# Linear attention between two layers: weights split inside the ternary layer, one stage for the features of 16 tiles, one for output and routing

## The diff under test

The weights of the linear attention are loaded and split inside the ternary layer, one quarter of a matrix a tile. The features of all 16 tiles run in one stage, with the biases prepared at its start in the memory of `U`, and with the weights of 14 experts converted in it. Output and routing of all 16 tiles run in one stage, with a tile's routing steps five to seven steps behind its first one; the last two experts and half of the shared expert are converted in pieces in it, and the copy to `xT3` goes from VectorE to ScalarE. Some buffers are merged (`k1`, `k_`, `v_`, `n1` and `n2` are gone, `kT` lies in `xT3`). One region at the bottom of SBUF, `m.arena`, holds in turn the ternary weights, QT, the weights of the linear attention and those of the shared expert. The diff is cut to its core.

```diff
-        t_fc = f.sb("t_fc", [P, NO, D], F16)
-        t_proj = f.sb("t_proj", [P, NP_, FF], F16)
+        t_fc = m.arena[:, 0:NO * D].rearrange("p (n k) -> p n k", k=D)
+        t_proj = m.arena[:, NO * D:NO * D + NP_ * FF].rearrange("p (n k) -> p n k", k=FF)
...
+        raw = [f.sb(f"raw{u}", [P, D], F32) for u in range(4)]
+        raw_in = [f.sem(f"raw_in{u}") for u in range(4)]
+        w1h_done, w1l_done = f.sems("w1h_done w1l_done")
...
+                def next_layer(t):
+                    i, k = divmod(t, KC)
+                    after(sp, w1l_done, t - 3)
+                    w = d["L1_attn_" + ("Wqk", "Wv", "Wu", "Wo")[i]]
+                    sp.dma_start(raw[t % 4][:, :], w[k * P:(k + 1) * P, :]).then_inc(raw_in[t % 4], 16)
+
+                unrolled(NT, [(0, next_layer), (3, xt), (5, ht(0)), (5, ht(1))])
...
+                def next_high(t):
+                    i, k = divmod(t, KC)
+                    act.wait_ge(raw_in[t % 4], 16 * (t // 4 + 1))
+                    act.activation(m.w1[:, i, 0, k, :], raw[t % 4][:, :], ACT.Copy, scale=WS).then_inc(w1h_done, 1)
+
+                unrolled(NT, [(4, gelu(0, 1, 2, 3)), (5, hhi), (4, square), (2, xhi), (4, h_norm), (1, next_high)])
...
+                def next_low(t):
+                    i, k = divmod(t, KC)
+                    dve.wait_ge(w1h_done, t + 1)
+                    dve.scalar_tensor_tensor(m.w1[:, i, 1, k, :], raw[t % 4][:, :], WS, m.w1[:, i, 0, k, :],
+                                             ALU.mult, ALU.subtract).then_inc(w1l_done, 1)
+
+                unrolled(NT, [(5, h_clip), (8, norm), (4, h_mean), (7, residual), (5, hlo), (4, h_var), (0, x_stats), (2, xlo), (1, x_norm), (1, next_low)])
...
-LIN_EXPERTS = 7
+LIN_EXPERTS = 14
...
-def linear_weights(nc, m, d):
...
+def biased(pe, m, out, i, xT):
+
+    for k in range(KC):
+        for n, (a, b) in enumerate(((0, 0), (0, 1), (1, 0))):
+            pe.matmul(out, xT[:, a, k, :], m.w1[:, i, b, k, :], start=(k == 0 and n == 0), stop=False)
+    return pe.matmul(out, m.ones_row[:, :], m.bias[:, i, :], start=False, stop=True)
...
-def linear_features(nc, m, d, b):
+def linear_features(nc, m, d):
...
+        brow = m.U[0:LO_ROW + 1, NT - 4:NT, :]
...
+        split = ExpertSplit(f, m, d, 6, 0, LIN_EXPERTS, 0)
...
                 sp.wait_ge(b_zero, 1)
                 for i, n in enumerate(("bqk", "bv", "bu", "bo")):
                     for row in (0, LO_ROW):
                         sp.dma_start(brow[row:row + 1, i, :], d[f"L1_attn_{n}"][None, :]).then_inc(b_in, 16)
+                split.transfers(sp)
                 for i, n in enumerate(("ln_g", "ln_b")):
                     sp.dma_start(m.ln_gb[:, i, :], d[f"L1_attn_{n}"][None, :].to_broadcast([P, D])).then_inc(m.gb_in, 16)
-
...
+                    if t == 0:
+                        pe.wait_ge(ones_done, 1)
+                        pe.wait_ge(bl_done, 1)
...
-                run_tiles(pe, TB, [(1, xt), (2, z), (3, kv)])
+                unrolled(NT, [(1, xt), (2, z), (3, kv)])
...
+                def biases(t):
+                    if t == 0:
+                        act.wait_ge(b_in, 16 * 8)
+                        act.activation(m.bias[:, :, :], brow, ACT.Copy, scale=WS).then_inc(bh_done, 1)
+
+                unrolled(NT, [(0, xhi), (0, biases), (2, nonlinear), (3, kt_hi), (3, kv_hi),
+                              (1, split.spread(split.high, act, NT))])
...
+                def biases(t):
+                    if t == 0:
+                        dve.wait_ge(bh_done, 1)
+                        dve.scalar_tensor_tensor(m.bias[low_row, :, :], m.U[low_row, NT - 4:NT, :], WS, m.bias[low_row, :, :],
+                                                 ALU.mult, ALU.subtract).then_inc(bl_done, 1)
...
+                unrolled(NT, [(0, biases), (1, xevac), (2, features), (3, kt_lo), (3, kv_lo),
+                              (1, split.spread(split.low, dve, NT))])
...
+                pool.memset(m.U[0:LO_ROW + 1, NT - 4:NT, :], 0.0).then_inc(b_zero, 1)
+                pool.memset(m.ones_row[:, :], 1.0).then_inc(ones_done, 1)
...
-def linear_output(nc, m, b):
-def route(nc, m, d):
+def linear_output_and_route(nc, m, d):
...
+        ps_x = f.ps("ps_x", [P, 2, KC, P], F16)
+        ps_l = f.ps("ps_l", [P, KC + 1, NE], F32)
...
+        split = ExpertSplit(f, m, d, 4, LIN_EXPERTS, NE - LIN_EXPERTS, 1)
...
-                unrolled(NT, [(0, split.spread(split.load, sp, NT)), (0, rows), (3, split.spread(split.store, sp, NT))])
+                unrolled(NT, [(0, split.spread(split.load, sp, NT)), (3, split.spread(split.store, sp, NT)), (5, rows)])
...
-                unrolled(NT, [(1, xt), (2, logit)])
+                unrolled(NT, [(3, wo), (2, wt), (0, q), (7, logit), (6, xt)])
...
+                def xevac(t):
+                    act.wait_ge(xt_done, t + 1)
+                    act.activation(m.xT3[:, :, :, t * P:(t + 1) * P], ps_x[:, :, :, :], ACT.Copy).then_inc(xt_evac, 1)
+
+                unrolled(NT, [(2, wevac), (1, whi), (5, xhi), (6, xevac), (2, split.spread(split.high, act, NT))])
...
+                dve.wait_ge(m.gb_in, 32)
+                unrolled(NT, [(1, gating), (4, norm), (0, stats), (3, residual), (7, levac),
+                              (2, split.spread(split.low, dve, NT))])
...
+                unrolled(NT, [(1, wlo), (0, lambda t: ln_q.root(pool, t, t % 2)),
+                              (3, lambda t: ln_r.root(pool, t, t % 2)), (5, xlo)])
...
+        m.kT = m.xT3
...
+        m.kv = sb("kv", [P, B, 2, KC, P], F16)
+        m.U = sb("U", [P, NT, D], F32)
+        linear_features(nc, m, d)
+        linear_output_and_route(nc, m, d)
...
+        m.arena = sb("arena", [P, 2 * 4 * KC * D], F16)
+        m.w1 = m.arena[:, :].rearrange("p (i a k n) -> p i a k n", i=4, a=2, k=KC)
+        size_g, size_d = 2 * KC * 2 * FE, 2 * 3 * D
+        m.ws_g = m.arena[:, 0:size_g].rearrange("p (c k n f) -> p c k n f", c=2, k=KC, n=2)
+        m.ws_d = m.arena[:, size_g:size_g + size_d].rearrange("p (c k n) -> p c k n", c=2, k=3)
...
-                    with nc.sbuf_tensor("QT", [P, HQ // 2, N], F16) as QT, \
+                    QT = m.arena[:, :].rearrange("p (h n) -> p h n", n=N)
...
-            ternary_ffn(nc, m)
+            ternary_ffn(nc, m, d)
...
-        linear_attention(nc, m, d)
```

More of the change, by code:

```diff
@@ L996, with __init__ @@
 PIECES = KC + len(FCH)
-LIN_EXPERTS = 7
+LIN_EXPERTS = 14
 class ExpertSplit:
[L1006 to L1013, removed]
+    def __init__(self, f, m, d, ring, first, count, shared):
+        self.m, self.d, self.ring, self.first = m, d, ring, first * PIECES
+        self.kept, self.count = count * PIECES, (count + shared) * PIECES
+        self.raw = [f.sb(f"sp_raw{u}", [P, 2 * FE], F32) for u in range(ring)]
+        self.parts = [f.sb(f"sp_parts{u}", [P, 2 * 2 * FE], F16) for u in range(ring)]
+        self.raw_in = [f.sem(f"sp_raw_in{u}") for u in range(ring)]
+        self.stored = [f.sem(f"sp_stored{u}") for u in range(ring)]
         self.hi_done, self.lo_done = f.sems("sp_hi_done sp_lo_done")
@@ L1023, in part @@
     def part(self, i, c):
-        _, _, _, rows, width = self.piece(i)
-        return self.parts[i % self.RING][0:rows, c * width:(c + 1) * width]
+        _, k, kd, rows, width = self.piece(i)
+        if i < self.kept:
+            return self.parts[i % self.ring][0:rows, c * width:(c + 1) * width]
+        if kd is None:
+            return self.m.ws_g[:, c, k, :, :].rearrange("p n f -> p (n f)")
+        return self.m.ws_d[0:rows, c, kd, :]
     def load(self, sp, i):
         e, k, kd, rows, width = self.piece(i)
[L1029 to L1032, removed]
+        after(sp, self.lo_done, i - self.ring + 1)
+        raw = self.raw[i % self.ring][0:rows, 0:width]
+        sem = self.raw_in[i % self.ring]
+        if kd is None and i < self.kept:
             sp.dma_start(raw, self.d["L1_ffn_w_gate_up"][e, k * P:(k + 1) * P, :]).then_inc(sem, 16)
+        elif kd is None:
+            both = self.d["L1_ffn_shared_gate_up"].rearrange("d (n x) -> d n x", n=2)
+            sp.dma_start(raw.rearrange("p (n f) -> p n f", n=2), both[k * P:(k + 1) * P, :, 0:FE]).then_inc(sem, 16)
+        elif i < self.kept:
+            sp.dma_start(raw, self.d["L1_ffn_w_down"][e, kd * P:kd * P + rows, :]).then_inc(sem, 16)
         else:
-            sp.dma_start(raw, self.d["L1_ffn_w_down"][e, kd * P:kd * P + rows, :]).then_inc(sem, 16)
+            sp.dma_start(raw, self.d["L1_ffn_shared_down"][kd * P:kd * P + rows, :]).then_inc(sem, 16)
     def store(self, sp, i):
+        if i >= self.kept:
+            return
         e, k, kd, _, width = self.piece(i)
@@ L1053, in wait_stored @@
     def wait_stored(self, sp):
-        for u in range(self.RING):
-            sp.wait_ge(self.stored[u], 16 * len(range(u, self.count, self.RING)))
+        for u in range(self.ring):
+            after(sp, self.stored[u], 16 * len(range(u, self.kept, self.ring)))
     def high(self, act, i):
```

(122 more changed lines are left out.)

257 lines of the change are left out of this document (106 added, 151 removed).

## The program it belongs to

```python
x = _layernorm(x + attention(x, wq, wk, wv, wo))
x = _layernorm(x + ternary_ffn(x, w_fc, w_proj))      # gelu between two layers with ternary weights
# linear attention, 16 heads of 32
q = k = x @ Wqk + bqk
v = silu(x @ Wv + bv); u = silu(x @ Wu + bu)
q = elu(heads(q)); kh = elu(heads(k))
kv = einsum('bhnd,bhne->bhde', kh, heads(v))
out = layernorm(einsum('bhnd,bhde->bhne', q, kv), ln_g, ln_b)
x = _layernorm(x + (u * out) @ Wo + bo)
# experts: the two best of 16 by softmax(x @ gate_w.T), and a shared one
x = _layernorm(x + experts(x, gate_w, w_gate_up, w_down) + shared(x, shared_gate_up, shared_down))
```

## Where the time went without the edit

| what | value |
|---|---|
| median of 3 executions | 1971.93 us (1968.43 to 1973.26) |
| the profiled execution's own time | 1969.48 us |
| its span | 1967.7 us |
| mean granted TensorE clock over the span | 0.928 |
| busy over the span: TensorE, VectorE, ScalarE, GpSimd | 83%, 62%, 47%, 21% |
| features of half the rows (1051 to 1143 us): TensorE, VectorE, ScalarE busy | 89.65, 66.72, 53.86 us of 92; clock 0.96, DMA share 0.94 |
| output of half the rows (1149 to 1199 us): the same | 39.30, 39.97, 13.10 us of 50; clock 0.85, DMA share 0.00 |
| routing (1353 to 1400 us): the same | 17.56, 25.00, 17.53 us of 47; clock 0.52, DMA share 0.68 |
| ternary layer (700 to 1040 us): the same | 283.75, 233.80, 189.59 us of 340; clock 0.93, DMA share 0.39 |
| one piece of expert weights, VectorE: features, routing | 801, 948 ns mean |
| one piece of expert weights, ScalarE: features, routing | 718, 709 ns mean |

### Its profile

One profiled execution on the slowest core, in us unless ns is written; L12 is line 12 of the kernel. 1 busy time (PEld: TensorE's weight loads), 2 busy tenths in 40 slices (PEclk: granted clock), 3 DMA queues, 4 the chain that ended last, 5 costly groups with the idle time before them and its releaser, 6 DMA issues. The chain is left out here.

```text
span 1967.7 us, 34154 instructions
## 1 busy us (share of the span) xinstructions
PE 1626.1 (83%) x12714; PEld 828.2 (42%) x12714; DVE 1210.9 (62%) x2031; ACT 926.9 (47%) x1592; POOL 412.5 (21%) x503
## 2 busy tenths in 40 slices
PE   0488999778899976999966977975399799999897
PEld 0363333235333322444422543443355455666564
DVE  2557898365789847788746776775652243333277
ACT  4354677715467771766625633532322143333232
POOL 0170000037000003123211222123353111111055
PEclk9798999989899998999987988987599899999999
DMA  8000000000000000456537914933500675646344
GB/s 317 1 1 1 2 2 2 1 1 1 2 2 2 2 2 10 82 86 107 88 86 281 341 73 170 338 120 115 199 2 1 239 251 174 199 145 201 116 124 134
DMA packets 153730, 197.79 MB, mean 101 GB/s; under 512 B 93802, under 2 KB 97096, under 8 KB 150880
## 3 DMA queue, kind: packets, MB, share of 16 engines
q1 hardware_dynamic: 142048, 168.08, 27.1%
q0 software_dynamic: 7344, 20.73, 3.8%
q10 hardware_dynamic: 4176, 6.82, 1.0%
HBM read 184.94 MB, written 56.40 MB: 123 GB/s over the span
## 5 line engine op out<-in xcount | busy, mean ns | idle before, releaser
L626 ACT ACTIVATE attn_prob<-attn_ps_t 128x512 f32<-128x512 f32 x576 | 312.6, 596 | 128.0 <-PE attn_ps_t L593 126.3
L645 DVE TENSOR_REDUCE attn_mx<-attn_ps_s 128x2 f32<-128x1024 f32 (+3 forms) x304 | 342.8, 1163 | 41.6 <-PE attn_ps_s L574 37.9
L1947 PE MATMUL sparse_ps_g<-wgate,sparse_xT 128*128 128x352 f16 x1128 | 185.6, 315 | 3.6 <-DVE sparse_xT L2025 3.6
L606 PE MATMUL attn_ps_o<-attn_prob,V 128*32 128x256 f32 x2304 | 174.8, 389 | 3.6 <-ACT attn_prob L626 2.7
L1947 PEld LDWEIGHTS sparse_ps_g<-wgate,sparse_xT 128*128 128x128 f16 x1128 | 105.3, 98 | 74.8 <-DVE sparse_xT L2025 24.8
L1133 PE MATMUL lin_ps_z<-w,lin_xT 128*128 128x512 f16 x576 | 135.7, 386 | 0.0
L593 PE MATMUL attn_ps_t<-QT,KT 64*128 64x256 f16 x1152 | 112.2, 273 | 18.7 <-ACT attn_prob L626 11.4
L873 PE MATMUL ffn_ps_fc<-wfcT,ffn_xT 128*128 128x512 f16 x512 | 114.8, 383 | 15.3 <-DMA ffn_xT<-ffn_x 15.3
L883 PE MATMUL ffn_ps_y<-wprojT,ffn_hT 128*128 128x512 f16 x512 | 117.6, 389 | 7.1 <-DMA ffn_hT<-ffn_h 7.1
L780 POOL TENSOR_TENSOR wo_o<-O,wo_o 128x512 f16<-128x512 f32 (+1 forms) x16 | 18.4, 1155 | 496.1 <-ACT wo_o L752 496.0
L574 PE MATMUL attn_ps_s<-KT,QT 64*128 64x512 f16 (+3 forms) x768 | 115.6, 337 | 2.1 <-DVE attn_mx L645 2.1
(11 more groups left out here) (312 smaller groups left out, 3007.5 us busy)
## 6 DMA issues: line engine op xcount, KB each, us to landing
wgate<-gate_d SPq DMA_DIRECT2D x47, 1408.0 KB
wdown<-down_d SPq DMA_DIRECT2D x47, 768.0 KB
lin_sp_raw<-in_L_ffn_w_gate_up_dram SPq DMA_DIRECT2D x56, 352.0 KB, 5.1
gate_d<-lin_sp_parts SPq DMA_DIRECT2D x56, 352.0 KB, 4.6
y_d<-sparse_y SPq DMA_DIRECT2D x47, 256.0 KB
down_d<-lin_sp_parts SPq DMA_DIRECT2D x42, 256.0 KB, 5.1
lin_sp_raw<-in_L_ffn_w_down_dram SPq DMA_DIRECT2D x28, 256.0 KB, 4.4
prep_w_fc<-in_L_ffn_w_fc_dram SPq DMA_DIRECT2D x4, 1024.0 KB
```

What stands on the lines that cost most here:

```text
L606: last = pe.matmul(ps_o[32 * jj:32 * jj + 32, 256 * half:256 * half + 256], V[:, kt, 4 * jg + jj, :], prob[(2 * q + jj // 2) % 4][:, half, ...
L626: act.activation(prob[g % 4][:, par, :, :], ps_t[:, (2 * g + par) % 3, :, :], ACT.Exp, scale=HD ** -0.5).then_inc(exp_done, 1)
L645: dve.tensor_reduce(mx[x % 2][:, c, :, at:at + per], ps_s[:, 2 * (r % 2):2 * (r % 2) + 2, 0:per * n].rearrange("p e (h k) -> p e h k", k=n ...
L1947: last = pe.matmul(ps_g[u][n][rows, :], xT[u][:, a, k, rows], w, start=(k == 0 and i == 0), stop=(k == KC - 1 and i == 2), skip_group_chec ...
```

## Measured

Faster: a run takes 3.0% less time than it did.

The changed kernel takes 1910.51 us (median of 4 runs, 1909.21 to 1915.75), the kernel before 1970.18 us on the same chip: a ratio of 0.9704, 95% interval 0.9676 to 0.9732. The span of the profiled execution went from 1967.7 to 1908.5 us, the mean granted clock from 0.928 to 0.944. Run once more, on another chip, the changed kernel took 1908.12 us beside 1967.43 us (0.9690, 0.9665 to 0.9714).

What follows compares the result with a forecast made beforehand. Stage ends leave TensorE idle; TensorE fills steady features, VectorE steady output. Terms minus 17, 13, 5 and 40, plus 3, sum to minus 72 us; in-order waits may take back 6, giving 1906 us, range 1884 to 1932.

Steps and rivals of the forecast that it cites:

- 17 us from the 29.83 us in which TensorE was idle: Between ternary layer and features: moving the weight stage away cuts TensorE's idle time from 29.8 to about 13 us, minus 17.
- 6 us for the biases: New stage end before the features: waits for a bias row zeroed, loaded, copied and subtracted in 2.28 us, some 6 us in all.
- 3 us for the extra work in the ternary layer: Ternary layer: 16 loads, copies and subtractions of 0.6 to 0.7 us each; engines have slack but queues are in order, plus 3.
- 13 us for two ends: Stage ends between ternary layer and shared expert: two further ends, 6.96 and 5.70 us, go away, minus 13.
- 5 us for one fill of the features in place of two: Features: 92.2 us for 8 tiles against 86.6 of steady work; one fill instead of two is worth minus 5.
- 6.1 us a tile: Merged output and routing: VectorE's work of 5.85 us a tile, taken as 6.1 us with waits, 98 us for 16 tiles.
- 18 us to fill and drain the stage: Merged output and routing: 18 us of fill and drain over seven lags, beside 98 us for the tiles, giving 116 us.
- minus 40 us: Output and routing: 156 us before, in two outputs, a gap and routing, become 116 us when merged, minus 40.
- the 4.43 us that VectorE was busy in a window of 4.65 us: Output tiles: steady tiles keep VectorE at 4.43 of 4.65 us, so 4.43 us is VectorE's output cost per merged tile.
- 1.25 us of weight pieces: Merged output and routing: each tile costs VectorE 21/16 of a 0.95 us weight piece.
- 6 us set aside for in-order waits in the merged loop: Merged loop: ScalarE's weight piece stands behind TensorE's last transpose of the step; such waits may take back 6 us.
- The way to a slower kernel: Ternary layer: extra loads hold up DMA transposes, 5 us lost a tile, 80 us in all, near 1983 us; slower 0.03.

## Review

### Why the prediction was right, and which term was off

**The cause of the result.** The change makes the kernel 59.7 us faster (1970.2 to 1910.5 us), because it removes stretches in which TensorE stood still and puts routing's light work beside the output's. Undone one at a time, its parts cost: output and routing one behind the other, with the copy of the transposed rows back on VectorE, 20.9 us; the weights of the linear attention loaded and split in a stage of their own, 13.5 us; the features in two stages, 12.4 us. That is 46.8 of the 59.3 us between the medians beside those runs; each of the three numbers is good to some 6 us. The part never run apart is the joining of the two outputs of 8 tiles. The traces put it near 12.6 us: 49.4 and 49.0 us against 91.5 us for 16 output tiles in one stage, and one stage end of 5.7 us less. That the parts add up to the whole so closely is partly chance, and it assumes that they don't act on one another. How much of the 20.9 us is the overlap and how much the copy's move to ScalarE, no run tells: the copy is 11.0 us of VectorE's work in 16 tiles, and VectorE sets the pace of the merged stage.

**The weights in the ternary layer.** The prediction took 17 us from the 29.83 us in which TensorE was idle, left 6 us for the biases, and added 3 us for the extra work in the ternary layer. The first feature product came 14.9 us earlier. The bias wait was there: 6.30 us of TensorE idle, in which a GpSimd subtraction took 2.73 instead of 1.14 us beside VectorE's subtraction for the bias row. The wait ahead of it was 9.82 us where a plain stage end had cost 6.96 us, and for 2.0 us of it GpSimd writes the memory of the biases and the row of ones before it turns to the first tile. The ternary layer did not grow at all, 236.3 us both times, with 8.3 us more work on VectorE. The engines that got the work had room for it (VectorE busy for 190.2 and ScalarE for 156.4 of the 236.3 us), TensorE with its 226.9 us got none, and the in-order queues cost nothing.

**The stage ends.** It took 13 us for two ends, and 5 us for one fill of the features in place of two. The traces show 10.1 and 3.5 us. The end that stayed grew from 5.70 to 8.24 us, as TensorE now waits there for the router's weights to arrive before its first product.

**Output and routing, the term that was off.** It took 6.1 us a tile and 18 us to fill and drain the stage, 116 us in all, minus 40 us. Measured were 6.85 us a steady tile, 123.8 us in all, minus 32.3 us: 16 tiles at that pace are 12 us more than forecast, and the 14.2 us left for fill and drain are 4 us less. Two readings of the tile were wrong. First, the prediction priced an output tile at the 4.43 us that VectorE was busy in a window of 4.65 us, and that window was cut by TensorE's rhythm. TensorE was still getting ahead of VectorE there: its output products started 4.65, 4.72, 5.05, 5.30 and 5.38 us apart in turn (from 1168.54 us on). VectorE's own rhythm in the same stretch was 5.38 us, with its instructions back to back. Timeline of VectorE in the kernel before, the same instruction of three tiles in turn:

```profile
1171.55 0.74 DVE L1337 SCALAR_TENSOR_TENSOR lino_n<-lino_ps_q,lino_lnq_mv,ln_gb 128x512 f32<-128x512 f32 x1
...
1176.93 0.74 DVE L1337 SCALAR_TENSOR_TENSOR lino_n<-lino_ps_q,lino_lnq_mv,ln_gb 128x512 f32<-128x512 f32 x1
...
1182.32 0.74 DVE L1337 SCALAR_TENSOR_TENSOR lino_n<-lino_ps_q,lino_lnq_mv,ln_gb 128x512 f32<-128x512 f32 x1
```

In the kernel with all 16 output tiles in a stage of their own, TensorE too settles at 5.37 us a tile once its lead is used up. Second, two engines held each other up. In the changed kernel, timelines of VectorE and GpSimd, with one tile's first step at 1284.17 and the next one's at 1291.06 us:

```profile
1283.37 0.88 DVE L1099 SCALAR_TENSOR_TENSOR out_sp_parts<-out_sp_raw,out_sp_parts 128x704 f16<-128x704 f32 x1
...
1283.45 1.21 POOL L713 TENSOR_TENSOR out_lnr_rstd<-out_lnr_var,minus_half 128x1 f32<-128x1 f32 x1 [0.88 <-DVE out_lnr_var L708]
...
1284.17 0.74 DVE L1447 SCALAR_TENSOR_TENSOR out_w<-out_ps_q,out_lnq_mv,ln_gb 128x512 f32<-128x512 f32 x1
...
1284.63 1.15 POOL L1518 TENSOR_TENSOR out_x<-X,out_x 128x512 f16<-128x512 f32 x1
...
1284.95 1.38 DVE L1451 SCALAR_TENSOR_TENSOR out_w<-out_w,out_lnq_rstd,ln_gb 128x512 f32<-128x512 f32 x1
...
1286.37 0.69 DVE L1454 SCALAR_TENSOR_TENSOR out_w<-U,out_w 128x512 f32<-128x512 f32 x1
...
1291.06 0.75 DVE L1447 SCALAR_TENSOR_TENSOR out_w<-out_ps_q,out_lnq_mv,ln_gb 128x512 f32<-128x512 f32 x1
```

VectorE's weight piece comes first, and GpSimd's one-column step behind it takes 1.21 us, where it took 0.55 us in the output stage before. GpSimd's subtraction runs from 1284.63 to 1285.78 us. VectorE's step at line 1451, whose two tensors both lie in SBUF, is issued in that time and takes 1.38 us; the step ahead of it, which reads PSUM and SBUF, takes 0.74 us as always. With that subtraction cut to one column, the step went from a mean of 1209 to 751 ns, and the stage got 6 to 7 us shorter (113 and 114 to 107 us). The Trainium skill, page "SBUF — State Buffer", section "Who interferes with whom", says that a VectorE instruction with two SBUF inputs contends with a GpSimd instruction that reads SBUF, and that the order of issue decides which one waits. By that rule the trace agrees: the step came later and was the one held up. It ends at 1286.33 us, 0.55 us behind GpSimd's, which is 0.2 us less than its own 0.75 us, so it was held up for most of the overlap but not quite for all of it.

Together: 5.38 us of output, 0.17 us of logit copy, 0.96 us of weight pieces (10 pieces in the 8 tiles, 7.7 us) and 0.46 us of hold-up (1209 less 752 ns) make 6.97 us, where 6.85 us was measured; short records overlap their successors by a little under 0.1 us, so the sum comes out slightly high. The prediction had 4.43 us of output, the same copy, 1.25 us of weight pieces and 0.25 us of waits: its pieces were too dear by 0.29 us, which hid part of the other two errors. That VectorE sets this pace was shown: with its weight pieces cut short, a tile took 6.23 us though TensorE still waited 1.03 us a tile for GpSimd.

**Why the total still held.** The prediction expected 66 us less: 72 us of gains and costs, less 6 us set aside for in-order waits in the merged loop. The span got 59.2 us shorter. Every gain was smaller than forecast: by 2.1 us at the weights (14.9 for 17), 2.9 us at the stage ends (10.1 for 13), 1.5 us in the features (3.5 for 5) and 7.7 us in output and routing (32.3 for 40), together 14.2 us; what follows the last logits took 1.6 us more. Against that stood the 6 us set aside and 3 us for the ternary layer. The 3 us were not needed at all, and the 6 us covered a loss of another kind. So the mechanism was right and 1910.5 us lies within 1884 to 1932, but that it came within 5 us of the forecast is partly luck. The way to a slower kernel, the ternary layer's transposes held up by the extra loads, did not occur.

### What to carry to other kernels

Between stages that meet at their ends, look at what is idle there: a stage that only loads and splits weights can go into an earlier one with slack, and light stages can run beside a heavy one. To forecast a merged loop, add the work of the engine that bounds it over one of its own periods, from one of its instructions to the same one of the next tile; a window cut by another engine's rhythm can catch a lead being filled. Then look for VectorE instructions with two tensors in SBUF and GpSimd instructions that read SBUF, which the merge brings together.

### What the runs showed of the hardware

A VectorE step with two SBUF tensors took 752 ns alone and 1417 ns on average in the kernel with VectorE's weight pieces cut to one column, where GpSimd's 1.15 us subtraction ran beside it; one with one operand in PSUM stayed at 744 ns. GpSimd lost as well: its one-column power, 550 ns in the output stage before, took 1.21 us where VectorE's weight piece had started 0.08 us ahead of it, and 0.55 us again with those pieces cut to one column. A GpSimd subtraction of 128x512 values took 2.73 us instead of 1.14 us where VectorE's 2.28 us subtraction on one row of 2048 values, both tensors in SBUF, had started 0.56 us ahead of it. In each of these pairs it was the later one that took longer.

With the features in two stages, the 12 matmuls of 512 columns behind the new stage end took 4.50 us where 2.76 us is their steady time: that stage end cost 1.7 us there beyond TensorE's wait of 7.96 us. The granted clock was 0.57 over that first work and 1.00 right behind it. In the single feature stage the clock was 0.99 over 179 us, with TensorE busy for 176.4 us.
